# Column sums, row statistics and first pairs moved around the start of image 1

**Profile.** One profiled execution on the slowest core, in us unless ns is written; L12 is line 12 of the kernel. 1 busy time (PEld: TensorE's weight loads), 2 busy tenths in 40 slices (PEclk: granted clock), 3 DMA queues, 4 the chain that ended last, 5 costly groups with the idle time before them and its releaser, 6 DMA issues.

```text
span 218.5 us, 2960 instructions; the slowest of 8 cores (212.7 to 218.5 us)
## 1 busy us (share of the span) xinstructions
PE 169.9 (78%) x1060; PEld 89.1 (41%) x1060; DVE 181.8 (83%) x237; ACT 125.4 (57%) x141; POOL 100.8 (46%) x113
## 2 busy tenths in 40 slices
PE   0487745766487798999899983999999999999840
PEld 0233322332245444555555541554444444444310
DVE  0448867878879997999999986969999999999970
ACT  2000000000015779888888985446999999999980
POOL 0000000000013687887878466414688788788630
PEclk9999999999999999999999999599999999999996
DMA  5999999999999999899999999943567877878877
GB/s 148 271 337 324 350 330 336 327 338 301 388 315 353 339 371 307 219 336 324 342 335 362 341 332 239 374 197 144 240 264 315 353 296 312 336 299 332 336 312 312
DMA packets 9950, 67.62 MB, mean 310 GB/s; under 512 B 1232, under 2 KB 1232, under 8 KB 2128
## 3 DMA queue, kind: packets, MB, share of 16 engines
q1 hardware_dynamic: 8496, 58.72, 76.3%
q10 hardware_dynamic: 1440, 8.71, 11.5%
HBM read 33.88 MB, written 33.55 MB: 309 GB/s over the span
## 4 chain that ended last, share of the span: by engine, by line
DMA 38%; PE 18%; ACT 17%; DVE 12%; issue 8%; POOL 3%; ACTq 1%; SPq 1%; DVEq 0%
DMA ring<-x 31%; ACT ring L442 9%; PE ps_w L712 8%; DMA out<-ring 7%; PE ps_s L699 6%; DVE ring L595 6%; ACT dcomp L429 4%; ACT ps_h L406 3%; POOL dcomp L352 3%; PE ps_f L647 2%; DVE bn L493 2%; DVE maskb L581 2%; ACTq L294 1%; DVE bn L505 1%; DVE dcomp L574 1%
## 5 line engine op out<-in xcount | busy, mean ns | idle before, releaser
L352 POOL TENSOR_TENSOR dcomp<-dcomp,maskb 128x512 f32<-128x512 f32 x62 | 70.7, 1162 | 29.6 <-DVE maskb L581 29.6
L493 DVE BATCH_NORM_STATS2 bn<-ring 128x6 f32<-128x512 f32 x96 | 61.0, 690 | 21.7 <-DMA ring<-x 21.6
L712 PE MATMUL ps_w<-dcomp,wout 64*128 64x512 f32 x256 | 69.1, 622 | 11.9 <-DVE ring L595 3.7
L442 ACT ACTIVATE ring<-ring,small 128x2048 f32<-128x2048 f32 x30 | 60.0, 1999 | 10.0 <-DVE ring L595 8.5
L595 DVE SCALAR_TENSOR_TENSOR ring<-ring,small,ps_w 128x1024 f32<-128x1024 f32 x48 | 60.8, 1275 | 2.0 <-PE ps_w L712 1.4
L647 PE MATMUL ps_w<-ring,par 128*64 128x256 f32 x256 | 35.1, 418 | 24.9 <-DMA ring<-x 16.6
L712 PEld LDWEIGHTS ps_w<-dcomp,wout 64*128 64x128 f32 x256 | 24.0, 187 | 37.7 <-POOL dcomp L352 19.4
L429 ACT ACTIVATE dcomp<-ps_s,par 128x1024 f32<-128x1024 f32 x31 | 36.9, 1190 | 4.1 <-PE ps_s L699 3.6
L699 PE MATMUL ps_s<-gates,wide 64*128 64x256 f32 x256 | 36.1, 397 | 2.7 <-ACT gates L422 0.7
L699 PEld LDWEIGHTS ps_s<-gates,wide 64*128 64x128 f32 x256 | 25.8, 191 | 23.5 <-issue 19.6
L647 PEld LDWEIGHTS ps_w<-ring,par 128*64 128x64 f32 x256 | 18.1, 148 | 41.1 <-DMA ring<-x 24.7
(11 more groups left out here) (57 smaller groups left out, 44.5 us busy)
## 6 DMA issues: line engine op xcount, KB each, us to landing
ring<-x SPq DMA_DIRECT2D x30, 1024.0 KB, 13.0
out<-ring SPq DMA_DIRECT2D x23, 1024.0 KB, 4.0
out<-ring ACTq DMA_DIRECT2D x8, 1024.0 KB, 13.2
ring<-x SPq DMA_DIRECT2D x4, 512.0 KB, 12.4
out<-ring SPq DMA_DIRECT2D x2, 512.0 KB, 9.4
par<-packed ACTq DMA_DIRECT2D x1, 283.5 KB, 11.5
par<-packed ACTq DMA_DIRECT2D x1, 32.0 KB, 7.4
```

The lines of the kernel that those rows point to most:

```text
L352: nc.gpsimd.tensor_tensor(d, d, maskb[:, g % MASKS, n], ALU.mult).then_inc(compared, 1)
L442: nc.scalar.activation(chunk(g), chunk(g), ACT.Identity, bias=bias).then_inc(out_ready, 1)
L493: last = nc.vector.bn_stats(bn[:, row:row + 2].rearrange("p r m -> p (r m)"), ring[:, g % RING, n, k].rearrange("p (r f) -> p f r", r=EVEN))
L712: last = nc.tensor.matmul(ps_w[:, n, k], wout[rows, b], dcomp[rows, g % COPIES, n], start=True, stop=True)
```

**Old kernel.**

- time, median of 2 runs (range): 219.45 us (219.43 to 219.48)
- profiled execution: its time; its span (slowest core): 220.25 us; 218.5 us
- spans of the 8 cores: 212.7 to 218.5 us
- granted TensorE clock, mean of a core: 0.963 to 0.992
- busy: TensorE, VectorE, ScalarE, GpSimd: 78%, 83%, 57%, 46%
- DMA: 67.62 MB, mean 310 GB/s
- chain that ended last: DMA 38%, PE 18%, ACT 17%, DVE 12%

**Reference program.**

```python
zt = _se_branch(jnp.mean(z, axis=2), w1, b1, w2, b2)      # z = _gn(x)
zf = _se_branch(jnp.mean(z, axis=3), w1, b1, w2, b2)
s = jnp.einsum('bctf,oc->botf', zf[:, :, :, None] * zt[:, :, None, :], wf) + bf
dcomp = jnp.where(s > THRESHOLDS, s, 0.0)
out = x + (jnp.einsum('bktf,ck->bctf', dcomp, wf2) + bf2) * z
```

**Change tried.** Image 0's folds wait for the chunk behind the one they read, and the last of them runs ahead of the group sums. Image 1's first fold goes from ahead of the squeeze to behind the spreading of S of chunk 0, and one fold is made at chunk 1 in place of one ahead of chunk 0. VectorE takes one unit instead of two ahead of the first compression, two behind it, and the fourth at chunk 0. GpSimd adds the first pair before it widens chunks 1 and 2. By the lists, ScalarE's squares of image 1's second chunk are taken at chunk 0 of image 0, where they were taken at chunk 2.

```diff
@@ -66,11 +66,11 @@
 
 
 
-FIRST_UNITS = 4
-UNITS = [0, 0, 1, 2, 3, 3, 3, 3, 3, 4, 3, 3]
+FIRST_UNITS = 3
+UNITS = [1, 0, 1, 2, 3, 3, 3, 3, 3, 4, 3, 3]
 TURN = len(UNITS) - 1
-FIRST_FOLDS = 2
-FOLDS = [0, 0, 1, 2, 3, 3, 3, 3, 3, 3, 3, 2]
+FIRST_FOLDS = 1
+FOLDS = [0, 1, 1, 2, 3, 3, 3, 3, 3, 3, 3, 2]
 LAST_FOLDS = PIECES * CH - FIRST_FOLDS - sum(FOLDS)
 assert FIRST_UNITS + sum(UNITS) == PIECES * CH and LAST_FOLDS == 4
 
@@ -95,7 +95,6 @@
 
 
 
-LAGGED = 2
 
 
 def packed(w1, b1, w2, b2, wf, bf, wf2, bf2):
@@ -265,9 +264,6 @@
         def chunk(g):
             return ring[:, g % RING].rearrange("p n k m -> p n (k m)")
 
-        def cols(n):
-            return slice(n * BANK, (n + 1) * BANK)
-
         def wait_loaded(eng, g, pieces=range(PIECES)):
             b, i = divmod(g, CH)
             if i == LAST:
@@ -374,11 +370,9 @@
             pool.wait_ge(half_set, 1)
             invert(0)
             pool.wait_ge(par_loaded, 16)
+            pair_up(PAIRED.start)
             widen(1)
             widen(2)
-            for c in second_pieces(range(FIRST_UNITS)):
-                if c in PAIRED:
-                    pair_up(c)
             widen(3)
             for g in range(1, B * CH):
                 compress(g)
@@ -390,7 +384,7 @@
                 if g + 3 < B * CH and g + 3 != CH + 1:
                     widen(g + 3)
                 for c in second_pieces(units_at(g - 1)):
-                    if c in PAIRED:
+                    if c in PAIRED[1:]:
                         pair_up(c)
 
         @block.scalar
@@ -613,9 +607,9 @@
             relu(0)
             out_weights(0)
             weigh(0)
-            units(2)
+            units(1)
             compress_first()
-            units(FIRST_UNITS - 2)
+            units(FIRST_UNITS - 1)
             for g in range(B * CH):
                 scale(g, 0)
                 if g == 0:
@@ -714,22 +708,24 @@
 
             pe.wait_ge(fold_loaded, 16)
             units = PIECES * CH
-            for unit in range(units - LAGGED - 1):
+            for i in range(LAST - 2):
+                wait_loaded(pe, i + 1)
+                for n in range(PIECES):
+                    fold(0, PIECES * i + n)
+            wait_loaded(pe, LAST - 1)
+            for unit in range(units - 3 * PIECES, units - PIECES - 1):
                 fold(0, unit)
-            wait_loaded(pe, LAST, [0])
-            for unit in range(units - LAGGED - 1, units - PIECES):
-                fold(0, unit)
-            wait_loaded(pe, LAST, [1])
-            fold(0, units - PIECES)
+            for n in range(PIECES):
+                wait_loaded(pe, LAST, [n])
+                fold(0, units - PIECES - 1 + n)
+            fold(0, units - 1)
             pe.wait_ge(par_loaded, 16)
             group_sums(0)
-            fold(0, units - 1)
-            fold(1, 0)
             squeeze(0)
             spread_rstd(0)
             excite(0)
             spread_s(0)
-            for unit in range(1, FIRST_FOLDS):
+            for unit in range(FIRST_FOLDS):
                 fold(1, unit)
             pe.wait_ge(wout_done, WOUT)
             folds = FIRST_FOLDS
```

**Effect.** New time over old: 1.013, so slower.

| | before | after |
|---|---|---|
| time, median (range; runs) | 219.47 us (218.67 to 220.41; 10) | 222.13 us (221.08 to 223.75; 11) |
| ratio, 95% interval | | 1.013 (1.0099 to 1.0161) |
| profiled execution: time; span | 220.25; 218.5 us | 222.03; 220.0 us |
| granted TensorE clock, mean of a core | 0.963 to 0.992 | 0.952 to 0.977 |
| DMA | mean 310 GB/s | mean 307 GB/s |

A forecast was written before the change was run, and what follows sets the result against it. It took DMA engines to bound the kernel up to the turn to image 1. Its terms, +0.1 us, +0.6 us at the first scaling and nothing net on ScalarE, half surviving, gave about +0.3 us: 219.7 us, range 218.1 to 221.4.

The forecast's parts named there:

- gains nothing on this core, since the squeeze waited for VectorE's weights: Ahead of image 0's squeeze: taking image 1's first fold out of that stretch gains nothing on this core.
- Up to 1 us gained where the squeeze no longer waits for the fold: At the squeeze, on cores whose loads come late: image 1's first fold no longer holds it, gaining up to 1 us.
- The last fold ahead of the group sums, at most 0.1 us: Behind the last half chunk: a second fold ends near 59.9 us, group sums start at 59.82; at most 0.1 us lost.
- First scaling 0.6 us later, since VectorE has one unit less ahead of the first compression and more behind it: On VectorE: compressions still start near 67.5 us, 2.4 us of units replace 1.9; first scaling moves from 71.3 to 71.9.
- Chunk 1's store 1 to 1.5 us later by ScalarE's squares: On ScalarE: squares moved behind chunk 0 put off chunk 1's store by 1 to 1.5 us, given back two chunks later.
- Half of a delay survives in DMA time: From first scaling to kernel time: half of the summed delay survives in DMA time, about +0.3 us.
- The prediction's way to a slower end: Late first stores starve reloads by 1.5 us; longer wait drops TensorE's clock for some 3 us: 224.2 us; over 2% slower: 0.05.

**Why the prediction was wrong.**

The kernel went from 219.47 to 222.13 us, ratio 1.013 (1.0099 to 1.0161), where 219.7 us and a range of 218.1 to 221.4 us were forecast.

**The main cause.** The change lowered TensorE's clock on the path to the first stores. Before, TensorE folded two units between image 0's group sums and its squeeze. At full clock nobody waited for them, but they kept TensorE at work. Without them it stands idle for 2.04 us instead of 0.17 us ahead of the squeeze, and all eight cores fall to 1.2 GHz (granted clock 0.50 to 0.76 over 62 to 66 us, where five of eight were at 1.00). The squeeze, the excitation, the spreading of S and the first gains lie on the path to the first stores and take nearly twice as long (spreading S: 2.08 for 1.13 us). With this part of the change alone the kernel was 1.57% slower (1.0103 to 1.0211), as much as with all of it. With eight matmuls added in the gap, whose result nobody reads, the clock stayed at 1.00 from 58 to 72 us on all cores and 0.6% came back (ratio 1.0071); with the folds put back to their old places behind image 0's group sums and behind its spreading of S, 0.9% came back (1.0044). The half per cent that is left is not explained. The Trainium skill, "TensorE: Matmul & The Clock Gate", Part 1 (the HAM clock gate), says that a monitor sets the clock by how busy the engine has recently been; these traces agree, as the two levels 0.50 and 1.00 and the effect of the added matmuls show.

**The step that failed.** The prediction said that taking image 1's first fold out of the stretch ahead of the squeeze "gains nothing on this core, since the squeeze waited for VectorE's weights", and priced the move at nothing; the fold moved ahead of the group sums it priced as a delay of at most 0.1 us. It looked at whether anything waited for the folds, and not at what TensorE did in their place. The two moves together, made alone, cost 3.0 us (222.70 against 219.67 us), through the clock. The gap could be read from the profile of before: the group sums end at 60.4 us and the squeeze starts at 62.45, with the folds between them. The price stood there too. Core 3 was at full clock in 54 to 62 us and then fell (0.82 in 62 to 66 us, 0.84 in 66 to 72): it took 21.9 us from the group sums to chunk 1's store, where the five cores at 1.00 from 62 us on took 21.0. Core 5, at 0.50 in 58 to 62 us, took 23.4 us, for another reason in the main: its two folds ran at the lower clock and held the squeeze, which started 4.6 us behind the group sums instead of 2.6.

**Up to 1 us gained where the squeeze no longer waits for the fold.** This was the prediction's way to a faster end. The first half of it came: the squeeze started 4.5 and 4.6 us behind the group sums on cores 4 and 5 before, and 2.6 us on all eight cores after. But what followed it ran at the lower clock, and chunk 1's store came at 24.5 us on both, 1.4 and 1.0 us later than before.

**The last fold ahead of the group sums, at most 0.1 us.** Right as a delay. By the prediction's own figures (57.84 us and twice 1.08) the second fold would end at 60.0 us, 0.2 us late; measured, two folds took 1.95 us together, ScalarE's sum ended at 59.23 us and the group sums started 0.15 us behind it, where it was 0.14 us before. Its real price was that it no longer filled the gap.

**First scaling 0.6 us later, since VectorE has one unit less ahead of the first compression and more behind it.** Missed. With VectorE's, ScalarE's and GpSimd's parts of the change alone it came 11.4 to 11.6 us behind the group sums on the cores at full clock from 62 us on, and 11.5 before. (The units cost 0.5 us more by the rows of before, 2.43 for 1.96 us.) The two first compressions on VectorE took 1.42 us instead of 2.09. GpSimd's addition of the first pair, which had run beside them, was moved ahead; in every kernel where it was moved they took 1.42 us, and where it stayed 2.07 to 2.10. The Trainium skill, "SBUF — State Buffer", section "SBUF: two separate sides", says that VectorE instructions with two SBUF inputs and GpSimd's share one pair of ports, which one of them holds for a whole instruction; 1.42 against 2.07 to 2.10 us agrees with it, though no run moved that addition alone.

**Chunk 1's store 1 to 1.5 us later by ScalarE's squares.** Missed too: on the same cores it came 20.85 to 21.09 us behind the group sums, 20.98 before, and chunk 3's came 0.4 to 0.7 us earlier. Some of the forecast delay is in it: chunk 0's first store came at 15.4 to 15.7 us instead of 16.1, so that about half a microsecond was lost again up to chunk 1's. VectorE's unit that was moved to chunk 0 (0.68 us) is a candidate beside ScalarE's squares, and no run parts the two. The parts on VectorE, ScalarE and GpSimd alone still made the kernel 0.5% slower (1.0022 to 1.008). Their clock over all executions was 0.969 against 0.975, but no run shows whether that is the reason.

**Half of a delay survives in DMA time.** The way was right, and the share was somewhat more than half for the clock's delay: chunk 1's store was issued 2.3 us later in the mean, the DMA share in 80 to 100 us fell from 0.96 to 0.89 (1.4 us), the second group sums came 1.3 us later, and the medians differ by 2.7 us, with 1.5 us between the two profiled spans.

**The prediction's way to a slower end** (224.2 us) had both halves, late first stores and a lower clock, but laid the clock to the wait ahead of the turn to image 1, and took it for a result of the late stores. The lower clock came more than 60 us earlier, and was itself what made the stores late.

**What to carry to other kernels.**

Work that nobody waits for may still be holding TensorE's clock: before moving it out of a gap, add up what is left of TensorE's work in that stretch, and look at the cores whose clock already dips there, since they show what a dip costs. If the work has to move, fill the gap with something; even matmuls whose result is dropped gave back 0.6% here. Read the clock of all cores, not only of the slowest: core 0, the slowest before, was at full clock from 54 to 100 us. And read where the clock falls, not only its mean: with the added matmuls the mean over all executions was 0.975, as before, and the kernel was still 0.7% slower; with the lagged folds alone it was 0.980, and the kernel no faster.

**What was not expected of the hardware.**

Behind an idle time of TensorE of 2.04 us ahead of the squeeze, all eight cores fell to 1.2 GHz; with the two folds there and at most 0.17 us idle, five of eight were at 2.4 GHz in 62 to 66 us. The eight cores of one execution, on the same program, did not fall alike: before, three were below 1.00 in 58 to 62 us and five were not. Where the clock is the same the times repeat closely: group sums to chunk 1's store took 20.96 to 20.99 us on the five cores of before at 1.00 from 62 us on, and 25.5 us on the six of eight where the lower clock lasted longest with only TensorE's folds moved.
